# A fused layer norm, RWKV-6 attention and FP4 feed-forward kernel: TensorE's loop written out, and six operations moved, split or dropped

### What is the reference?

```
y = ri @ (S + uh[:, None] * kv)
S = di[:, None] * S + kv
```

### Which lines change?

- TensorE: the loop over steps 2 to 6 becomes a Python loop, so that each step has instructions of its own. The other engines keep their loops.
- `keep_busy` and its three calls go.
- Key rescale 0 moves from POOL to VectorE, behind query rescale 0 and ahead of the bonus copy.
- The stream W signals after its first half; POOL adds x in two operations of half the size (`add_x_decay`), and the decay product on TensorE waits for each half in its turn.
- POOL adds x to G ahead of scaling hidden unit 6.
- VectorE's levels: query rescale 2 ahead of scaling unit 0, rounding of unit 0 behind unit 1's product, the statistics of the next chunk ahead of unit 3's product. ScalarE: `head_xn` ahead of unit 2's absolute value and the hidden copy, which change places. POOL: `head_rstd` ahead of key rescale 6.

```diff
@@ TensorE, front
-                pe.wait_ge(s_mix, before(step, 5) + 1)
-                pe.wait_ge(s_xx, before(step, 5) + 1)
+                pe.wait_ge(s_wxx, through(step))
                 for k in range(HALVES):
+                    if k:
+                        pe.wait_ge(s_mix, before(step, 5) + 1)
+                        pe.wait_ge(s_xx, before(step, 5) + 1)
                     for th in range(2):
...
@@ TensorE, levels (three places)
-                if tail:
-                    keep_busy(step, 3)
...
@@ TensorE
-            with pe.Fori(2, CHUNKS - 1) as step:
+            for step in range(2, CHUNKS - 1):
@@ ScalarE, levels
-                hidden(step, 0)
-                hidden_abs(step, 2)
                 if more:
                     head_xn(step + 1)
+                hidden_abs(step, 2)
+                hidden(step, 0)
                 hidden_abs(step, 3)
@@ VectorE, stream
-                    if h == 0:
+                    if h == 0 and f == W_MIX:
+                        ins.then_inc(s_wmix, 1)
+                    elif h == 0:
                         ins.then_inc(dve_own, dve_did.one())
@@ VectorE, levels
                 rescale_queries(step, 0)
+                lone = dt[:, DT_AT[1]:DT_AT[1] + HBS * L].rearrange("p (n two) -> p n two", two=2)[:, :, 1]
+                k = kk[:].rearrange("p b (n two) -> p (b n) two", two=2)[:, :, 0]
+                v.tensor_tensor(k, k, lone, ALU.mult).then_inc(s_kup, 1)
                 v.wait_ge(s_bonmm, through(step))
...
                 ffn_product(step, 0)
+                rescale_queries(step, 2)
                 ffn_scale(step, 0)
-                rescale_queries(step, 2)
-                ffn_round(step, 0)
                 keep_level(step, 2)
                 ffn_product(step, 1)
+                ffn_round(step, 0)
                 rescale_queries(step, 3)
                 ffn_scale(step, 1)
                 keep_level(step, 3)
                 ffn_product(step, 2)
                 rescale_queries(step, 4)
                 ffn_round(step, 1)
+                if more:
+                    head_stats(step + 1)
                 ffn_product(step, 3)
                 rescale_queries(step, 5)
-                if more:
-                    head_stats(step + 1)
@@ POOL
+            def add_x_decay(step):
+                pool.wait_ge(s_wmix, through(step))
+                x3 = xx[:, W_MIX].rearrange("p h (b t) -> p (h b) t", b=B)
+                pool.tensor_tensor(x3[:, 0:B], x3[:, 0:B], xnt0[:, 0:B], ALU.add).then_inc(s_wxx, 1)
+                pool.wait_ge(s_mix, before(step, 5) + 1)
+                pool.tensor_tensor(x3[:, B:], x3[:, B:], xnt0[:, B:], ALU.add).then_inc(s_xx, 1)
@@ POOL, front
-                add_x(step, W_MIX, 0)
+                add_x_decay(step)
                 add_x(step, K_MIX, 1)
...
                 add_x(step, R_MIX, 3)
-                if tail:
-                    scale_hidden(prev, 6)
                 add_x(step, G_MIX, 4)
...
                 if tail:
+                    scale_hidden(prev, 6)
                     scale_hidden(prev, 7)
@@ POOL, levels
-                rescale_keys(step, 0)
                 rescale_keys(step, 1)
...
                 rescale_keys(step, 5)
-                rescale_keys(step, 6)
                 if more:
                     head_rstd(step + 1)
+                rescale_keys(step, 6)
                 scale_hidden(step, 2)
```

More of the change, by code:

```diff
@@ L215, in build @@
         s_z, s_xqn, s_att, s_hm, s_hqn, s_fo, s_wq = sem("s_z"), sem("s_xqn"), sem("s_att"), sem("s_hm"), sem("s_hqn"), sem("s_fo"), sem("s_wq")
+        s_wmix, s_wxx = sem("s_wmix"), sem("s_wxx")
         s_pinit, s_dx, s_xx, s_rk, s_kup, s_vb = sem("s_pinit"), sem("s_dx"), sem("s_xx"), sem("s_rk"), sem("s_kup"), sem("s_vb")
@@ L349, in gate_up @@
                 mm.then_inc(s_gu, 1)
[L351 to L355, removed]
             def hidden_transposes(step, b):
@@ L1296, in rescale_keys @@
                 pool.wait_ge(s_lev, before(step, 7) + n + 1)
-                if n:
-                    pool.wait_ge(s_kup, before(step, 7) + n)
+                pool.wait_ge(s_kup, before(step, 7) + n)
                 over = dt[:, DT_AT[m]:DT_AT[m] + HBS * L // m].rearrange("p (n two) -> p n two", two=2)[:, :, 1]
                 k = kk[:].rearrange("p b (n two m) -> p (b n) two m", two=2, m=m)[:, :, 0, :]
[L1301 to L1304, removed]
+                pool.tensor_tensor(k, k, bcast(over, m), ALU.mult).then_inc(s_kup, 1)
             def y_centre(step):
```

### What did one profiled run look like?

How to read it: one execution, slowest core, us unless ns; L and a number is a source line. 1 busy time by engine, 2 the same in 40 slices (tenths; PEclk the granted TensorE clock), 3 DMA queues, 4 the chain that set the end, 5 groups by cost and what they waited for, 6 DMA issues and landing times.

```text
span 806.2 us, 17350 instructions
## 1 busy us (share of the span) xinstructions
PE 683.1 (85%) x6873; PEld 498.3 (62%) x6873; DVE 621.4 (77%) x1085; ACT 288.1 (36%) x500; POOL 358.5 (44%) x245
## 2 busy tenths in 40 slices
PE   0486879989989979999799897998699998998986
PEld 0143765657756767568657576476575677575765
DVE  1899868888777866788587885878757887888783
ACT  2032152533534143532425334252433425253312
POOL 2455545335443434535353352624534354533550
PEclk9888999999999989999899998999989999999999
DMA  7001000000000000000000000000000000000000
GB/s 225 16 0 27 2 2 2 0 28 28 2 1 26 2 29 1 1 27 2 29 0 1 28 26 5 0 8 22 28 2 1 26 2 28 1 1 2 28 2 26
DMA packets 13994, 13.85 MB, mean 17 GB/s; under 512 B 1888, under 2 KB 13664, under 8 KB 13920
## 3 DMA queue, kind: packets, MB, share of 16 engines
q1 hardware_dynamic: 13920, 12.73, 4.9%
HBM read 8.53 MB, written 4.19 MB: 16 GB/s over the span
## 4 chain that ended last, share of the span: by engine, by line
PE 38%; DVE 24%; issue 21%; POOL 10%; ACT 4%; SPq 2%; DMA 1%; POOLq 0%; DVEq 0%; ACTq 0%
PE gu L347 6%; PE ft L372 5%; PE pair L333 3%; PE pair L545 3%; PE pair L439 3%; POOL kk L1302 3%; POOL xx L1273 3%; DVE xx L986 3%; PE pair L322 3%; PE pair L409 2%; DVE hv L902 2%; PE pair L456 2%; POOL kk L1304 2%; PE pair L459 2%; PE ft L365 2%
## 5 line engine op out<-in xcount | busy, mean ns | idle before, releaser
L1282 POOL TENSOR_TENSOR raw<-hv,hsc 128x352 f32<-128x352 f32 x64 | 50.4, 788 | 140.3 <-DVE hv L904 140.3
L1273 POOL TENSOR_TENSOR xx<-xx,xnt 128x1024 f32<-128x1024 f32 x40 | 86.6, 2173 | 51.2 <-DVE xx L986 51.2
L333 PE MATMUL pair<-xx,wproj 128*128 128x512 f32 x192 | 98.6, 661 | 10.0 <-POOL xx L1273 10.0
L372 PE MATMUL ft<-wdn,raw 128*128 128x256 f32 (+1 forms) x384 | 96.1, 392 | 3.5 <-ACT raw L727 3.5
L347 PE MATMUL gu<-wgu_hi,xqt_hi 128*128 128x352 f32 x256 | 88.8, 347 | 8.7 <-DVE hv L1000 8.7
L1302 POOL TENSOR_TENSOR kk<-kk,dt 128x512 f32<-128x512 f32 x48 | 65.9, 1373 | 65.2 <-PE pair L409 48.1
L706 ACT ACTIVATE sg<-gu 128x352 f32<-128x352 f32 x64 | 29.7, 465 | 152.3 <-PE gu L347 152.3
L372 PEld LDWEIGHTS ft<-wdn,raw 128*128 128x128 f32 (+1 forms) x384 | 68.3, 189 | 25.6 <-issue 14.0
L347 PE MATMUL gu<-wgu_hi,xqt_lo 128*128 128x352 f32 x256 | 82.5, 322 | 0.0
L347 PE MATMUL gu<-wgu_lo,xqt_hi 128*128 128x352 f32 x256 | 82.5, 322 | 0.0
L409 PE MATMUL pair<-rr,kk 64*64 64x64 f32 (+1 forms) x2880 | 68.8, 228 | 13.5 <-POOL kk L1304 8.6
(11 more groups left out here) (143 smaller groups left out, 1356.3 us busy)
## 6 DMA issues: line engine op xcount, KB each, us to landing
xl<-in_x SPq DMA_DIRECT2D x8, 512.0 KB, 3.8
out<-raw SPq DMA_DIRECT2D x8, 512.0 KB, 3.5
raw<-in_w_gu SPq DMA_DIRECT2D x1, 1408.0 KB, 9.5
wproj<-in_w_proj SPq DMA_DIRECT2D x1, 1280.0 KB, 6.3
raw<-in_w_dn SPq DMA_DIRECT2D x1, 704.0 KB, 10.1
wblora<-in_b_lora SPq DMA_DIRECT2D x8, 32.0 KB, 1.8
walora<-in_w_lora SPq DMA_DIRECT2D x1, 160.0 KB, 2.9
wtdb<-in_td_b SPq DMA_DIRECT2D x2, 64.0 KB, 2.2
```

What stands on the lines that cost most here:

```text
L333: mm = pe.matmul(to[:, h * N:(h + 1) * N], wproj[:, w, k, h * P:(h + 1) * P], xx[:, f, k, :], start=(k == 0), stop=(k == HALVES - 1))
L372: mm = pe.matmul(dn, hxt[0:w, t, :], wdn[0:w, t, :], start=(t == 0), stop=(t == KT - 1))
L1273: pool.tensor_tensor(x3, x3, xnt0, ALU.add).then_inc(s_xx, 1)
L1282: pool.tensor_tensor(blocked(to), hidden_blocks(u), bcast(hsc[:, u % 2, 0, :], BLOCK), ALU.mult).then_inc(s_hx, 1)
```

### What were the times without the change?

| | |
|---|---|
| time, three runs | 817.72, 810.2, 806.6 us; median 810.2 |
| the profiled execution | 807.94 us, span 806.2 us |
| mean granted TensorE clock | 0.958 of full speed |
| busy: PE, PEld | 683.1 us (85%), 498.3 us (62%) |
| busy: DVE, ACT, POOL | 621.4 (77%), 288.1 (36%), 358.5 us (44%) |
| the chain that ended last, by engine | PE 38%, DVE 24%, issue 21%, POOL 10% |
| DMA | 13.85 MB, mean 17 GB/s |

### Faster or slower?

The kernel now needs 3.6% less time.

The changed kernel takes 782.36 us (median of 4 runs, 780.27 to 783.22), the kernel before 810.14 in the runs beside it: a ratio of 0.964, 95% interval 0.957 to 0.971. The forecast was 772; the time lies in its range, 10 us above the point. The profiled execution took 783.22 us for a span of 781.4.

A forecast was written before the change was run, and what follows sets the result against it. TensorE, busy some 90%, was taken as the bound, VectorE close behind. Written-out loop -20.7 us plus seven times -2.2 gives -36.1, with -0.2 for the last step: 807.94 to 771.6, stated as 772 for the median; range 756 to 787.

The forecast's parts named there:

- writing out, per jump: TensorE's step edges: without the loop's jump each of four steps loses 5.2 us, -20.7 in all.
- levels, up to the recurrence: Levels: key rescale 0 on VectorE, fillers out and rounding 0 later nearly cancel, -0.2 us a step.
- statistics: Before the transposes of xn: earlier statistics and normalisation remove TensorE's whole wait, -1.7 us a step.
- W in halves: Decay product and K's addition: adding x to W in halves ends K's addition earlier, -0.6 us a step.
- G first: Front: G's early addition takes turns with rounding 6, delaying unit 7's product and G's projection, +0.3 us a step.
- The bound of -14.7: Writing out TensorE's loop: smallest gain, if the clock dip of 0.57 some 25 us later outlives the jump.
- the down product covers it: Before level 6: the previous step's down product, some 3 us, hides unit 3's product and query rescale 5 coming 2 us later.
- Seven step edges and seven fronts: Whole kernel: multiplier of the per-step sum of -2.2 us, counting edges 0 to 1 up to 6 to 7.
- Clock without fillers: Rival, levels: without fillers TensorE's clock falls, up to 19 us a step, 905 us if wholly low; chance 0.03.
- Everything falls well: Rival, front and levels: G's addition gains 1.17 and levels 1.2 us a step, 755 us; chance 0.13.
- the levels give it back: Rival, levels: VectorE collisions start the recurrence 1.7 us later a step, using up xn's gain, 785 us; chance 0.20.

The follow-up runs named there:

- loop alone: Kernel before with only TensorE's loop over steps 2 to 6 written out; 792.58 us, ratio 0.979.
- statistics back: Changed kernel with the next chunk's statistics, deviation and ScalarE's normalisation in their old places; 786.74 us, ratio 0.972.
- W whole: Changed kernel with x added to W in one operation and the decay product waiting for the whole; 782.87 us, ratio 0.967.
- unit 6's scaling first: Changed kernel with POOL's old order in the front, hidden unit 6 scaled ahead of G's addition; 781.62 us.

### Why was the prediction right in its mechanisms and 10 us short?

Steps, by the terms of the sum (per clean step; the earlier trace rows to now: 90.21 - 88.16 = 2.05 against 2.2):

| term | predicted | measured | by |
|---|---|---|---|
| writing out, per jump | -5.2 | -5.2 | loop alone |
| levels, up to the recurrence | -0.2 | -0.25 | changed kernel with the statistics back, 43.70 against 43.95 in a step of before |
| statistics | -1.7 | -1.31 | statistics back |
| W in halves | -0.6 | -0.51 | W whole |
| G first | +0.3 | 0.0 | unit 6's scaling first |

**Writing out** was right to a tenth, and so was the reason: the trace already held a step without the jump. The tenth is luck of the profile: in the second one of before the four steps with a jump average 96.03, 5.8 over a step without. The bound of -14.7 fell: the second dip went with the jump.
**Levels:** right, also in the detail. Key rescale 3 starts 31.38 after the output projection against 29.30 in a step of before ("about 2 us later"), level 4 at 32.56 against 32.10 ("0.4"). The -0.25 holds with the statistics in their old place; beside the moved statistics, key rescale 0 and rounding 0 are a loss of 0.31 (both undone, 86.74 to 86.43). The terms are not independent, which the sum took them to be.
**Statistics:** the wait of 1.72 went whole, but the sentence "the down product covers it" failed by 0.43 us: query rescale 5 ends when TensorE has already come to level 6.
**G:** the shape of the collision came out as drawn from the earlier trace rows, its end 0.3 better. The Trainium skill, GPSIMD Engine Reference, Key points, states that this engine shares its SBUF interfaces with VectorE, with contention where a VectorE instruction has two SBUF inputs; by that rule the move gains nothing. The trace agrees: the clean step is 88.16 with it, 88.11 without.
**The step that failed** is the multiplier. "Seven step edges and seven fronts" counted step 0 as one of seven alike. There the sum had -2.2 and the profile shows +5.07, a miss of 7.3 us. The term for the statistics had no ground there: no down product stands in front of level 6 of step 0 to cover them (1.2 us of wait), and in the profile that the sum started from TensorE came to the transposes of xn without the wait that they were to take away (in the second profile it waited 1.35):
```profile
114.62 1.09 PE L302 MATMUL pair<-consts,xn 128*128 128x128 f32 x8
```
The larger part of the +5.07 is the clock. Two dips of 1.7 in the steps, where before had one, and one in the tail (+1.50 against -0.2) make 3.4 of the other 4.3. The head of before that I started from, 157.13 at a clock of 0.96, was the best but one of the fourteen profiles. I had the row for it: the 0.72 at the thin end of step 0, which I read as harmless for later steps, and didn't ask what it could become in step 0.
**Clock without fillers:** this rival fell (four clean steps of six at 1.00 without them, one dip in six with them). But the row that spoke against it, step 0's levels at 1.00, was that of one execution: in the second profile of before the same 26 us were granted 0.89. The Trainium skill, TensorE: Matmul & The Clock Gate, section What's actually happening, states that activity releases the throttle. The trace agrees in another place: in step 0, where TensorE stood idle for 8.07 us and then ran at 0.51, its lower level (1.2 GHz), work that nothing reads kept it at 1.00.
**Everything falls well** (755) and **the levels give it back** (785) both fell; 782 came from neither, though the second's number is near. That it still lies in the range is luck: the range reached to 787 for the sake of the levels' rival, and no term stood for the head. A slip of reading changed nothing: VectorE is busy from 75%, not 77%, of a step.

### What carries over to other kernels?

If one copy of a loop's body runs without the jump, its trace already prices writing the loop out: take the difference of windows. Price the first step by itself, since TensorE can lose its clock where it waits there (0.51 behind an idle of 8.07 us here), and the time then differs between executions of the same code; compare variants by clean steps, not by medians alone. When moving an operation ahead on one engine, ask who waits for what it collides with on the other: here the move alone was worth 0, and together with the product put in front of the rounding 88.11 - 86.74 = 1.37 us a step.

### What was not expected of the hardware?

Unchanged code in step 0 was granted a mean clock from 0.84 to 0.94 in three profiles, and 0.86 to 0.96 in three others (one of them with the loop behind it written out): heads 5 to 6 us apart. Two additions of 512 columns on POOL take 1.19 and 1.18, together 0.2 more than the 2.15 that half of 4.30 makes for one with 1024, so halving cost little. A tiny power on four columns took 1.35 us on POOL before and 1.02 after it was moved; why is open.
